# The embedding stage reordered and unrolled, and the router's and the state-space stage's roots moved from GpSimd to ScalarE

## The edit

The embedding: TensorE runs 16 matmuls of ones before its first data. The first patches and the patch weights come in halves, the weights by ScalarE's queue, and are split in halves. The other loads are spread between the groups. The loop over groups is unrolled, the fold of v's weights runs inside the next-to-last group, the first layer norm inside the last, and the last group's transposes in the first chunk of attention. The state-space and router stage: all its loops are unrolled. The root of both norms is an exponential of -0.5 times a logarithm on ScalarE, the product with the mean is on VectorE, and GpSimd keeps only the scatters. The router's norm is written once, into the rows that are scattered, and TensorE transposes from there.

```diff
+        def pipeline(body, end):
+
+            for c in range(end):
                 body(c, c % 2, c // 2)
...
+            for k, half in ((slice(0, KH), s["patch_a"]), (slice(KH, KP), s["patch_b"])):
+                sp.dma_start(pst[0][:, k, :], patches[0, :, k, :]).then_inc(half, 16)
+            for dst, src in ((clst[:], cls), (pos0t[:], pos0), (posb[:], pos), (tokbt[:], tok_b), (idt[:], ident)):
                 sp.dma_start(dst, src).then_inc(s["first_loaded"], 16)
...
+            load_group(2)
+            load_group(3)
+            for dst, src in ((dpt[:], d_param), (bvt[:], b_v), (lat[:], log_a), (k_st, w_k), (q_st, w_q), (b_st, b_wT),
+                             (c_st, c_wT), (v_st, w_vT), (p_st, w_p)):
                 sp.dma_start(dst, src).then_inc(s["loaded"], 16)
+            load_group(4)
+            for dst, src in ((bkt[:], b_k), (bqt[:], b_q), (bpt[:], b_p), (b1t[:], b1), (b2t[:], b2), (cosT[:], rot_cos),
+                             (sinT[:], rot_sin)):
+                sp.dma_start(dst, src).then_inc(s["late_loaded"], 16)
+            load_group(5)
+            for dst, src in ((msk[:], mask), (wr[:], w_r), (base[:], slotbase), (rev[:], revno), (upf[:], upper),
+                             (tno[:], tokno)):
+                sp.dma_start(dst, src).then_inc(s["late_loaded"], 16)
+            load_group(6)
+            sp.dma_start(w1st[:], w1T).then_inc(s["late_loaded"], 16)
...
+        def ln_rstd_act(act, n):
+
+            act.wait_ge(s["mv_done"], n + 1)
+            act.wait_ge(s["xn_done"], n)
+            nc.scalar.activation(lv[:], mv[:, :, 1], ACT.Ln, bias=epst[:, 0:1]).then_inc(s["lv_done"], 1)
+            act.wait_ge(s["lv_done"], n - (2 * NCH + 1))
+            nc.scalar.activation(rstd[:], lv[:], ACT.Exp, scale=-0.5).then_inc(s["rstd_done"], 1)
+
+        def ln_nb_dve(dve, n):
+
+            dve.wait_ge(s["rstd_done"], n + 1)
+            dve.wait_ge(s["xn_done"], n)
+            nc.vector.scalar_tensor_tensor(nb[:], mv[:, :, 0], -1.0, rstd[:], ALU.mult, ALU.mult).then_inc(s["nb_done"], 1)
...
+            pe.wait_ge(s["set_pool"], 4)
+            for i in range(WARM):
+                nc.tensor.matmul(O[:, 0:P], onesf[:], onesf[:], start=True, stop=True)
...
+            pe.wait_ge(s["wp_lo"], 1)
+            pe.wait_ge(s["elo_done"], 1)
+            for m in range(KD):
+                project(0, m, range(0, KH))
+            pe.wait_ge(s["wp_lo"], 2)
+            pe.wait_ge(s["elo_done"], 2)
+            for m in range(KD):
+                i = project(0, m, range(KH, KP))
+            i.then_inc(s["e_ps"], 1)
...
+                project(g, 0, range(KP))
+                if g == G - 2:
+                    fold_v()
+                if g == G - 1:
+                    pe.wait_ge(s["e_h"], 12)
+                    ln_transpose(pe, 0)
+                project(g, 1, range(KP)).then_inc(s["e_ps"], 1)
+                if g == G - 1:
+                    pe.wait_ge(s["set_gam"], 2)
+                    pe.wait_ge(s["e_emb"], G - 1)
+                    nc.tensor.matmul(S[:, 0:2], onesf[:], gsum[:], start=True, stop=True).then_inc(s["set_pe"], 1)
+                    pe.wait_ge(s["lo_done"], 1)
+                elif g == G - 2:
+                    pe.wait_ge(s["set_dve"], 3)
+                embed_back(g - 1)
...
+                    if dst is R and first:
+                        embed_back(G - 1)
...
-                pe.wait_ge(s["rxn_done"], c + 1)
+                pe.wait_ge(s["rows_done"], c + 1)
                 if not (fixed(c) and c == 0):
                     pe.wait_ge(s["rx_done"], c)
                 for t in range(TPC):
                     for k in range(KD):
-                        i = nc.tensor.transpose(banks(R, T)[:, k, t * TT:(t + 1) * TT], rxt[:, t, k * P:(k + 1) * P],
-                                                idt[0:TT, 0:TT])
+                        i = nc.tensor.transpose(banks(R, T)[:, k, t * TT:(t + 1) * TT],
+                                                tiles(rows, c)[:, t, k * P:(k + 1) * P], idt[0:TT, 0:TT])
                 i.then_inc(s["rxT_done"], 1)
...
+            for k, half in ((slice(0, KH), s["wp_a"]), (slice(KH, KP), s["wp_b"])):
+                act.dma_start(wp_st[:, k, :], w_patch[:, k, :]).then_inc(half, 16)
...
+            for k, half, w_half in ((slice(0, KH), s["patch_a"], s["wp_a"]), (slice(KH, KP), s["patch_b"], s["wp_b"])):
+                act.wait_ge(w_half, 16)
+                nc.scalar.activation(wphi[:, k, :], wp_st[:, k, :], ACT.Copy).then_inc(s["wp_hi"], 1)
+                act.wait_ge(half, 16)
+                nc.scalar.activation(ehi[0][:, k, :], pst[0][:, k, :], ACT.Copy).then_inc(s["ehi_done"], 1)
...
+                if g > 2:
+                    embed_out(g - 3)
+                if g == 4:
+                    act.wait_ge(s["loaded"], 16 * N_LOADED)
+                    for dst, src in ((khi, k_st), (qhi, q_st)):
+                        nc.scalar.activation(dst[:], src, ACT.Copy)
+                if g == 5:
+                    act.wait_ge(s["set_dve"], 1)
+                    for dst, src in ((bhi, b_st), (dhi, dmat[:])):
+                        nc.scalar.activation(dst[:], src, ACT.Copy)
+                    nc.scalar.activation(chi[:], c_st, ACT.Copy).then_inc(s["set_hi"], 1)
+                    nc.scalar.activation(at[:], lat[:].to_broadcast([P, L]), ACT.Exp).then_inc(s["set_act"], 1)
             act.wait_ge(s["set_pe"], 1)
-            nc.scalar.activation(vhi[:], banks(S, D), ACT.Copy)
-            nc.scalar.activation(bvp[:], R[0:L, 0:D], ACT.Copy).then_inc(s["set_hi"], 1)
...
-                def router_norm(dst, done):
-
-                    for t in range(TPC):
-                        i = nc.scalar.activation(dst[:, t, :], tiles(h, c - 3)[:, t, :], ACT.Identity,
-                                                 scale=rrstd[:, t:t + 1], bias=rnb[:, t:t + 1])
-                    i.then_inc(done, 1)
-
                 if live(c, -1):
                     ln_hi(act, n + 1, 1 - u)
+                if live(c, 3):
+                    act.wait_ge(s["rmv_done"], c - 2)
+                    nc.scalar.activation(rlv[:], rmv[:, :, 1], ACT.Ln, bias=epst[:, 0:1]).then_inc(s["rlv_done"], 1)
+                    act.wait_ge(s["rlv_done"], c - 2)
+                    nc.scalar.activation(rrstd[:], rlv[:], ACT.Exp, scale=-0.5).then_inc(s["rrs_done"], 1)
                 if live(c, 4):
                     act.wait_ge(s["rxT_done"], c - 3)
...
+                if live(c, -2):
+                    ln_rstd_act(act, n + 2)
                 if u == 0 and live_group(half, ROUTE // 2):
                     g = half - ROUTE // 2
                     act.wait_ge(s["rt"], g * RT_ALL + 2)
                     nc.scalar.activation(r8[1][:], r8[0][:], ACT.Exp).then_inc(s["rt_act"], 1)
                 if live(c, 3):
                     act.wait_ge(s["rnb_done"], c - 2)
-                    if not (fixed(c) and c == 3):
-                        act.wait_ge(s["rxT_done"], c - 3)
-                    router_norm(rxt[:], s["rxn_done"])
+                    for t in range(TPC):
+                        i = nc.scalar.activation(tiles(rows, c - 3)[:, t, 0:D], tiles(h, c - 3)[:, t, :], ACT.Identity,
+                                                 scale=rrstd[:, t:t + 1], bias=rnb[:, t:t + 1])
+                    i.then_inc(s["rows_done"], 1)
                 if live(c, -2):
                     ln_norm_act(act, n + 2, c + 2)
-                if live(c, 3):
-                    router_norm(tiles(rows, c - 3)[:, :, 0:D], s["rows_done"])
 
                 if fixed(c) and c == NCH + 3:
...
+            for k in (slice(0, KH), slice(KH, KP)):
+                half = 1 if k.start == 0 else 2
+                dve.wait_ge(s["wp_hi"], half)
+                nc.vector.tensor_tensor(wplo[:, k, :], wp_st[:, k, :], wphi[:, k, :].bitcast(F32),
+                                        ALU.subtract).then_inc(s["wp_lo"], 1)
+                dve.wait_ge(s["ehi_done"], half)
+                nc.vector.tensor_tensor(elo[0][:, k, :], pst[0][:, k, :], ehi[0][:, k, :].bitcast(F32),
+                                        ALU.subtract).then_inc(s["elo_done"], 1)
...
+                if live(c, 3):
+                    dve.wait_ge(s["rrs_done"], c - 2)
+                    if c > 3:
+                        dve.wait_ge(s["rows_done"], c - 3)
+                    nc.vector.scalar_tensor_tensor(rnb[:], rmv[:, :, 0], -1.0, rrstd[:], ALU.mult,
+                                                   ALU.mult).then_inc(s["rnb_done"], 1)
...
+                if live(c, -2):
+                    ln_nb_dve(dve, n + 2)
...
-                if live(c, -2):
-                    ln_rstd(pool, c + (2 * NCH + 2))
                 dispatch(0)
-                if live(c, 2):
-                    m = c - 2
-                    pool.wait_ge(s["rmv_done"], m + 1)
-                    if not (fixed(m) and m == 0):
-                        pool.wait_ge(s["rows_done"], m)
```

(184 more changed lines are left out.)

24 lines of the change are left out of this document (7 added, 17 removed).

## The program it belongs to

```python
h = concat([cls, patches @ W.T + b]) + pos_embed          # (64, 37, 256)
h = concat([h, txt], axis=1)                              # (64, 69, 256)
h = h + attention(layernorm(h))      # rotated k, q; softplus(scores) @ v @ Wp
h = h + ternary_ffn(layernorm(h))    # weights rounded to -1, 0, 1
h = h + ssm(layernorm(h))            # s_t = exp(log_A) * s_(t-1) + B x_t ; y = C s + D x
x = layernorm(h)                     # router and experts: groups of 552 tokens, 8 experts, top 2
logits = x @ router_w                # (.., 8); argmax, second argmax, softmax gates
slot = position of the token in its expert's queue       # capacity 140 per group and expert
h = h + sum over the two choices of gate * (gelu(x @ w0[e]) * (x @ w1[e])) @ wo[e]
```

## The kernel as it stood

| quantity | value |
|---|---|
| median of 3 runs (range) | 1479.71 us (1478.43 to 1480.52) |
| the profiled execution: its time, and its span | 1480.82 us, 1479.0 us |
| busy in the span: PE, PEld, DVE, ACT, POOL | 91%, 89%, 54%, 48%, 31% |
| granted TensorE clock, mean | 0.949 |
| first matmul of the embedding, first matmul of attention | 14.03 us, 81.00 us |
| first patches: ScalarE's split begins, and takes; VectorE's takes | 10.25 us, 1.64 us; 1.96 us |
| stage of state-space layer and router | about 430 to 627 us |
| starts of three scatters in a row on GpSimd | 566.77, 568.26, 569.75 us |
| scatters in all, mean of one | 96, 1214 ns |
| router rows: the row norm on ScalarE, one tile | 590 ns, three tiles, twice a chunk |

### Profiler output for the unedited kernel

The page is one execution under the profiler, slowest core; times in us unless marked ns, Lnnn a source line. Parts: engine busy times, 40 slices in busy tenths (PEclk is TensorE's granted clock), DMA queues, the critical chain, the costliest instruction groups (busy, mean ns, idle before and its releaser), DMA issues.

```text
span 1479.0 us, 28330 instructions
## 1 busy us (share of the span) xinstructions
PE 1344.5 (91%) x9638; PEld 1316.3 (89%) x9638; DVE 797.8 (54%) x2015; ACT 716.4 (48%) x1561; POOL 465.4 (31%) x526
## 2 busy tenths in 40 slices
PE   6889998999977766299999999999999999999997
PEld 6879998899976665299999999999999999999997
DVE  3478887577767865543543544544435435435432
ACT  3545555788857644343443444434435434434432
POOL 0156776111113677782121111111111112121211
PEclk9999999899999766599999999999999999999999
DMA  8940000200001122225142041030041130230000
GB/s 287 243 101 0 0 0 25 91 1 0 1 0 40 52 54 66 61 57 171 13 121 48 9 137 30 11 136 12 1 146 20 14 135 12 70 87 9 11 10 11
DMA packets 89092, 84.72 MB, mean 57 GB/s; under 512 B 39844, under 2 KB 80224, under 8 KB 88784
## 3 DMA queue, kind: packets, MB, share of 16 engines
q1 hardware_dynamic: 44496, 70.86, 15.1%
q0 software_dynamic: 44544, 13.22, 6.1%
HBM read 56.84 MB, written 32.56 MB: 60 GB/s over the span
## 4 chain that ended last, share of the span: by engine, by line
PE 57%; POOL 4%; issue 3%; DVE 1%; DMA 0%; POOLq 0%; ACT 0%; SPq 0%; DVEq 0%; ACTq 0%
PE S L514 7%; PE S L516 7%; PE S L515 7%; PE O L801 6%; PE O L802 6%; PE O L803 6%; PE R L516 6%; PE R L514 5%; PE R L515 5%; POOL xrows L1422 3%; PE X L764 1%; POOL rrstd L1437 1%; DMA gr<-xrows 0%; POOL rstd L452 0%; POOLq L91 0%
## 5 line engine op out<-in xcount | busy, mean ns | idle before, releaser
L1458 POOL DMA_INDIRECT out_h<-ys,tix x72 | 152.1, 2113 | 656.1 <-ACT ys L1018 403.2
L1329 DVE TENSOR_TENSOR hm<-gl,S 128x374 f32<-128x374 f32 (+1 forms) x144 | 78.3, 544 | 360.1 <-ACT gl L997 360.1
L801 PE MATMUL O<-wohi,mhi 128*124 128x256 f32 (+3 forms) x792 | 224.6, 284 | 0.0
L802 PE MATMUL O<-wolo,mhi 128*124 128x256 f32 (+3 forms) x792 | 222.4, 281 | 0.0
L803 PE MATMUL O<-wohi,mlo 128*124 128x256 f32 (+3 forms) x792 | 222.2, 281 | 0.0
L514 PE MATMUL S<-gxhi,whi 128*128 128x374 f32 (+3 forms) x576 | 192.7, 334 | 2.5 <-DVE gxlo L1308 2.0
L516 PE MATMUL S<-gxhi,wlo 128*128 128x374 f32 (+3 forms) x576 | 192.3, 334 | 0.0
L515 PE MATMUL S<-gxlo,whi 128*128 128x374 f32 (+3 forms) x576 | 192.0, 333 | 0.0
L516 PE MATMUL R<-gxhi,wlo 128*128 128x374 f32 (+1 forms) x480 | 159.9, 333 | 0.0
L514 PE MATMUL R<-gxhi,whi 128*128 128x374 f32 (+1 forms) x480 | 159.6, 333 | 0.0
L515 PE MATMUL R<-gxlo,whi 128*128 128x374 f32 (+1 forms) x480 | 159.5, 332 | 0.0
(11 more groups left out here) (231 smaller groups left out, 3329.9 us busy)
## 6 DMA issues: line engine op xcount, KB each, us to landing
wst<-in_w SPq DMA_DIRECT2D x16, 1368.0 KB, 8.9
wost<-in_wo SPq DMA_DIRECT2D x8, 1280.0 KB
xrows<-wst SPq DMA_DIRECT2D x1, 9275.0 KB, 43.8
pst<-in_patches SPq DMA_DIRECT2D x8, 864.0 KB, 4.7
out_h<-h SPq DMA_DIRECT2D x16, 276.0 KB
gr<-xrows SPq DMA_DIRECT2D x16, 258.8 KB
gr<-xrows SPq DMA_DIRECT2D x24, 128.4 KB
gr<-xrows SPq DMA_DIRECT2D x8, 256.7 KB
```

The lines of the kernel that those rows point to most:

```text
L801: nc.tensor.matmul(o, lh, wohi[0:hn, i, :], start=i == 0, stop=False)
L802: nc.tensor.matmul(o, lh, wolo[0:hn, i, :], start=False, stop=False)
L1329: nc.vector.tensor_tensor(hm[i % 2][0:hn, 0:n], gl[i % 2][0:hn, 0:n], banks((S, R)[i % 2], n, hn)[:, 1, :], ALU.mult).then_inc(s["hm_done" ...
L1458: pool.indirect_dma_start(out=out, out_offset=bass.IndirectOffsetOnAxis(tix[j][0:a, t:t + 1], 0), in_=ys[t][0:a, :], in_offset=None, bound ...
```

## A guess before measuring

The prediction took GpSimd to bound the router stage, then VectorE, and TensorE's waits to hold up the embedding. Savings of 12, 21 and 14 us summed to 47 us, giving 1433 us, between 1416 and 1451.

## Measured

The edit saved 2.4% of the run time.

| | before | after |
|---|---|---|
| median (range) | 1479.49 us (1478.43 to 1480.52) | 1444.55 us (1441.70 to 1445.58) |
| ratio, 95% interval | | 0.9758, 0.9740 to 0.9775 |
| span of the profiled execution | 1479.0 us | 1443.5 us |
| first matmul on data | 14.03 us | 8.48 us |
| first copy of a key in attention | 84.16 us | 63.60 us |

The kernel is 34.9 us faster. In the profiled executions 18.7 us of it are there when the state-space stage begins, and 16.8 us more when the experts begin (200.9 us from the first scan to the first expert matmul, then 184.1). From there to the end both traces take 848.2 us.

The account below looks back on a forecast made before the run.

Parts of the forecast that it names:

- the sum: Whole kernel: 12 us from the embedding, 21 from six router chunks, 14 from four more; 47 us saved, 1433 us.
- The embedding is worth 12 us: 5 at the start, 7 of the later waits.: Embedding: halved first patches and moved weight splits and transposes cut TensorE's waits, 12 us in all.
- The two steps: Embedding: first matmul near 9 us instead of 14.0, saving 5 us; 7 of the 8.8 us of waits behind it.
- GpSimd bounds the router stage, at 13.15 and later 11.05 us a chunk; with the roots gone it gates nothing.: Router: six scatters, 9 us, and two roots near 2.1 us each fill a GpSimd chunk; without roots it gates nothing.
- VectorE becomes the bound at about 9.7 us a chunk, which saves 21 us over six chunks.: Router: VectorE needs about 8.2 us a chunk, near 9.7 with hand-offs; six chunks save 3.5 us each, 21 us.
- Four more chunks fall from 11.05 to 7.5 us, 14 us.: Router, later chunks where VectorE has less to do: four fall from 11.05 to about 7.5 us, saving 14 us.
- ScalarE gains four small operations, worth no more than 2 us.: Router: ScalarE loses three row norms of 0.59 us and gains four small operations; no more than 2 us from that.
- the strongest way to a slower kernel: Router: roots behind ScalarE's result copy make a serial loop, 14 us a chunk for sixteen chunks, 1490 us; slower 0.03.
- The scatters stay hidden.: Scatters need about 143 us and end after the routing, but the first expert chunk needs only 36 of them.

## Looking back

### Why the prediction was right in direction and in range, and what it mis-sized

The measured outcome, 1479.5 to 1444.6 us, has two causes. The larger is the embedding: alone, put into the kernel before, it gave 1461.2 us against 1481.4 (ratio 0.9862), 20 us. The other is that the roots left GpSimd's stream of scatters: with both roots put back between the scatters the kernel after took 1459.8 us (ratio 0.9858, against 0.9758 with them on ScalarE), so moving them is worth 15 us. This is what is left of a gain of 28 us and a loss of 13 us, told below. The forecast of 1433 us, between 1416 and 1451, held the time, with 47 us forecast and 34.9 us measured. That it came this near is in part luck: against the sum the embedding gave 7 us more, the six chunks of the state-space layer with scatters beside everything 12 us less, the part behind them 3 us more, and 9 us were lost ahead of the scatters, for which the sum took nothing.

- *The embedding is worth 12 us: 5 at the start, 7 of the later waits.* The two steps were right, the term too small: 20.6 us at the first key copy of attention (84.16 to 63.60 us), 18.7 us at the start of the state-space stage. The start moved by 5.6 us and the later waits of TensorE fell from 8.8 to 2.1 us, together 12.3 us, as forecast. Left out were the slow matmuls around each pause. In the kernel before they are 0.24 us apart from 14.4 to 19.7 us and again from 57.5 to 60.6 us, where 0.13 us is the pace elsewhere, and 0.23 us apart from 81.4 to 84.4 us; the last group's transposes also moved behind the first key matmuls. By counts of matmuls at either pace the three stretches are worth at most about 2.5, 1.5 and 1.5 us, an estimate; how much of it a later wait would have hidden, and what each edit of the embedding gave, was not measured. These paces are those of the two clock levels, 1.2 and 2.4 GHz: 288 columns at 0.24 us are 1.2 a nanosecond. The profile's granted clock shows the lower level in the last two stretches (a mean of 0.68 from 56 to 60 us, 0.50 from 80 to 84 us) but reads 1.00 from 14 to 18 us, so for the first one it rests on the spacing alone. The Trainium skill, page "TensorE: Matmul & The Clock Gate", part "The HAM clock gate", says that an idle array stands at 1.2 GHz and that activity releases it; by that rule, the trace agrees, with 0.24 us after an idle 14 us and 0.13 us later. The matmuls of ones that the change runs first are not what was gained: without them the kernel took 1444.6 us, the same.

- *GpSimd bounds the router stage, at 13.15 and later 11.05 us a chunk; with the roots gone it gates nothing.* Right. In the kernel before, from 490 to 560 us, ScalarE's layer norm waited 18.8 us for GpSimd's root, and TensorE's transposes 20.7 us for that norm. With both roots put back, 13.13 us from root to root returned; with them gone, no part of the chain that ended last is GpSimd's.

- *VectorE becomes the bound at about 9.7 us a chunk, which saves 21 us over six chunks.* This is the step that failed most. Between the scans of chunks 8 and 14, where the scatters run beside everything, 72.0 us became 63.1 us, 8.9 us saved. The pace before was 12.0 us on the mean, not 13.15. GpSimd itself goes at 13 to 14 us a chunk from its first scatters on (its layer-norm roots start at 487.14, 500.96 and 514.16 us), but a root serves a norm that the scan reaches two chunks later, and the first two chunks with scatters took 9.8 us each. The spacing of late roots was taken for that of every scan. The pace after is 10.5 us a chunk, not 9.7. VectorE's 8.2 us of work a chunk were right (49.2 us busy from 479 to 542 us, six chunks); the hand-offs between engines took 2.3 us and not 1.5, and no engine is full there (TensorE is busy for 51.0 of the 63 us). With the layer norm's root back on GpSimd the first four of these chunks took 9.8 us each on the mean, against 10.5 us for the same four, so most of the excess, too, goes with the root's move to ScalarE.

- *Four more chunks fall from 11.05 to 7.5 us, 14 us.* Near: from the scan of chunk 14 to the last chunk's router norm 45.4 us became 28.0, 17.4 us saved. This is the router's root alone: the layer norm has no more roots to take there, with both roots on GpSimd the part took 45.4 us again, and with only the layer norm's there 27.8 us.

- *ScalarE gains four small operations, worth no more than 2 us.* Wrong in kind. Their busy time is small (0.28 and 0.20 us for a logarithm and an exponential), their place isn't: the layer norm's root stands in ScalarE's order behind the copy of a result that TensorE must finish first, and VectorE waits for the root before it goes on. The stretch from the scan of chunk 0 to that of chunk 8, ahead of the scatters, where GpSimd had been idle enough to take the roots early, became 9.2 us longer (58.4 to 67.5 us). With the layer norm's roots back on GpSimd for those steps only, it took 58.2 us and the kernel 1433.5 us (ratio 0.9671); with them there in all steps, 1431.7 us (0.9662). The forecast had named this chain across ScalarE, VectorE and TensorE, but only as the strongest way to a slower kernel, at 14 us a chunk for sixteen chunks; what came was 8.4 us a chunk instead of 7.3 over the first eight, with a mean granted clock of 0.61 instead of 0.80 in a part of it. The sum took nothing for it.

- *The scatters stay hidden.* Right: the last starts at 629.4 us, 34 us after the experts have begun at 595.3 us, and the chain that ended last has no GpSimd in it.

The Trainium skill, page "Perfetto Trace Analysis", section "Optimizing GPSIMD Operations", advises other engines than GpSimd where possible. The runs agree for the router's root, which gained 28 us by leaving (1459.8 us with both roots on GpSimd, 1431.7 with only the layer norm's there), and disagree for the layer norm's: about 13 us lost by moving it, 1431.7 to 1444.6 us, in ratios 0.9662 to 0.9758. The measurement decides. Of the 28 us, 17.6 are in the part behind chunk 14 (45.4 to 27.8 us), which only the router's root can have given; the 9.7 us between chunks 8 and 14 (70.8 to 61.1 us) came as the second of two roots left the stream, and whether the layer norm's would have done as well was not run. The page "ScalarE: Activation LUTs", section "Table sets: the hidden batching unit", says that exponential and logarithm share one table set, so that a chain of both takes one load; the trace agrees, with the exponential 0.31 us behind the logarithm (459.23 and 459.54 us) and no load between; the two table loads of the whole trace are at 1.65 and 599.23 us, outside this stage.

### What to carry to other kernels

Work that is cheap in busy time can be dear in its place: before moving a short operation, list what stands ahead of it in the new engine's order, and who waits behind it. Here the same kind of root was worth moving in one of two places (28 us gained, and about 13 us lost). An engine with room is a good home for such an operation until its whole stream is slower than the rest: with one root beside six scatters GpSimd took 11.02 us from root to root and the kernel 1431.7 us, with two roots 13.13 us and 1459.8 us. And read a pace from the start of a stage as well as from its end: where one engine works two chunks ahead of another, its pace is seen in the other only two chunks later.

### What the runs showed of the hardware

A root of three columns on GpSimd took far more of the stream than its own duration: 0.88 us for the power itself, but about 2.0 us of the stream, with its three small operations and 0.8 us until the next scatter starts (scatters 1.49 us apart, then 508.68, 510.17 and, past the root, 513.68 us). On ScalarE a logarithm and an exponential on the same three columns took 0.28 and 0.20 us.

Matmuls at half pace at the very start cost next to nothing here: with them 0.24 us apart up to 12.0 us instead of 0.13, the key copy 55 us later moved by 0.4 us and the kernel took 1444.60 us against 1444.55, since a wait of 1.9 us for the next split shrank to 0.4 us. The profile's granted clock reads 1.00 in that stretch (8 to 12 us) in both kernels, so there the lower pace shows only in the spacing of the matmuls.

TensorE's mean granted clock in the router stage moved with waits that another engine's order made: with the layer norm's roots on GpSimd it was 0.80 over 26 us with 155 matmuls, with them on ScalarE 0.61 over 31 us with 160.
